# Block softmax attention: the running maximum's scan behind the last two block sums, low parts held back, one key projection in a pair's third slot

## The chip, the cores and the metric

One NeuronCore of one Trainium2 chip. The time is that of the device for one execution of the program, in microseconds (us), the median of the runs. Engines are named as the profile names them: PE is TensorE (PEld its weight loads), DVE is VectorE, ACT is ScalarE, POOL is GpSimd, SP is SyncE.

## What is computed

A model of four layers on x of shape (4, 1024, 128), each added to x after a layer norm: an attention with sigmoid scores, an expert layer, an attention in blocks with a softmax (16 heads of 64), the expert layer again. The change is in the third one, whose core is this, with key blocks of 64 for every head and row of queries:

```python
def step(carry, kv):
    o, m, l = carry
    s = jnp.einsum('bhnqd,bhkd->bhnqk', qb, kj) * scale
    m_new = jnp.maximum(m, s.max(axis=-1))
    p = jnp.exp(s - m_new[..., None])
    alpha = jnp.exp(m - m_new)
    l_new = alpha * l + p.sum(axis=-1)
    o_new = (alpha[..., None] * o + jnp.einsum('bhnqk,bhkd->bhnqd', p, vj)) / l_new[..., None]
    return ((o_new, m_new, l_new), None)
```

The output is divided by the running sum in every block, so the result is not that of a plain softmax, and the kernel needs the running maximum and the running sum after each of the 16 blocks of a row.

## The kernel before, in words

`block_softmax_attention` works on pairs of heads: 4 batches times 8 pairs give 32 pairs. A pair has four **slots** (`GPP`), called first to fourth here (r = 0 to 3 in the code, modulo 4), and there are 128 slots and four more at the end without scores. A slot has four **tiles** (k = 0 to 3, `GT`): two heads by two blocks of 128 queries, each tile 128 queries by all 1024 keys.

The engines run the same loop over slots, each with its own order written out by hand in a function `slot`:

- *TensorE* per tile: the scores of tile k (L2405: four matmuls, a high and a low part of the keys for each half of the keys) into one of two banks, then eight transpositions (`turn`, L2418) of the probabilities of the slot three back (`LAG`). After k=0 come the sixteen products with V of the slot before that (L2386), after k=1 the output projection (L2430) into the bank `misc`. The score of tile k waits until the exp of tile k-2 has emptied its bank (`prob_ready`); across slots this means that k=0 waits for the exp of k=2 of the slot before.
- For the next pair TensorE also projects queries and keys, in four pieces `u` = 0 to 3 (`qk_proj`, L2360), and values in two (`v_proj`, L2369), at the end of tiles k=2 and k=3. All go through `misc`, whose last reader each writer waits for (`misc_free`).
- *ScalarE* per tile: copies of the turned tiles (L2492), where there was a projection two copies of it (`high`, L2470 and L2471), then the exp of the score tile (L2507). After k=0 the exp of the falls of the maximum (L2512, `b_fall`), which waits for `gap_ready`, and then the copy of the accumulated output (L2486, `b_oT`), for which TensorE's output projection waits.
- *VectorE* per tile: block maxima (L2555), their negated maximum (L2563), block sums of tile k-2 (L2542). At k=0 it closes the slot before: scan of the running maximum (L2565), block sums of the tiles 2 and 3, the subtraction that gives the falls (L2569, which raises `gap_ready`), scan of the running sum (L2571), reciprocal (L2572). At k=1: the product with the falls (L2560), the update of X (L2578), the scan that makes the weights (L2585).
- *POOL*: at a slot's start the low parts of what was projected in the slot before (L2622, `low`), then four multiplications of probabilities by weights (L2628), which wait for `weight_ready`.
- *SP* is a queue in program order. For each pair: load hidden states and weights of the next, deal the high part of q, its low part, the high part of k, its low part (each waits for `high_only` or `qk_taken`), and in the first twelve pairs pieces of a clearing of the sorted rows (L624).

Beside this `BesideSlots` (`late`) spreads the router and sorter work of the next layer over three runs of 32 slots from slot 37 on: a transposition (`turn`) through `misc` at t=13 and t=17, a routing product (`route`) one tile later, a count at t=21. The slots of t=13, 17 and 21 are third slots of a pair. In the code

```python
    m_i = chain.mark(...)   # the instruction raises the chain's semaphore
    chain.wait(m_i)         # the engine waits until that one is complete
    chain.link(...)         # both at once
```

## Time and profile before

| | us |
|---|---|
| three runs: median (lowest to highest) | 2512.51 (2512.49 to 2518.15) |
| span of the profiled execution | 2524.1 |
| PE busy | 2303.2 (91%) |
| PEld busy | 1763.9 (70%) |
| DVE busy | 2215.7 (88%) |
| ACT busy | 1658.7 (66%) |
| POOL busy | 1477.1 (59%) |

The profiled execution was not timed apart from its profile: what it has of its own is its span, 2524.1 us from the first to the last instruction, 11.6 us above the median of the runs. The slots with scores run from 527 to 2206 us of it. "Busy" of PE counts matmuls that are pipelined, with ends that are modelled; where an engine is said to wait, read the distance between the starts of its instructions. In the timelines each row has start, duration, engine, line, operation, what it writes and reads, how many are merged, and in brackets the idle time before it and what ended that.

### The profile page before, as it was taken

The numbers are of one execution on the slowest core, as the hardware profiler recorded it, in microseconds if no ns is written. First come the engines' busy times: TensorE is split into PE (matmuls) and PEld (weight loads), VectorE is DVE, ScalarE is ACT, GpSimd is POOL, SyncE is SP. The second block draws the span as 40 slices with busy tenths as digits, with TensorE's granted clock in tenths as the row PEclk, the third lists the DMA queues.
The fourth block names the chain that finished last, engine by engine and source line by source line (L and its number), as shares of the span: only waits on it lengthen the run. The fifth ranks groups of instructions, "written<-read, shape, count | busy, mean of one in ns | idle before, by whom it ended". The sixth has DMA issues, their size and how long they took to land. (4 is left out here: it accounts for less than half of the span.)

```text
span 2524.1 us, 44143 instructions
## 1 busy us (share of the span) xinstructions
PE 2303.2 (91%) x14954; PEld 1763.9 (70%) x14954; DVE 2215.7 (88%) x4723; ACT 1658.7 (66%) x2901; POOL 1477.1 (59%) x1073
## 2 busy tenths in 40 slices
PE   5996699659999999999999999999999999957995
PEld 3553588537777777777777777777777777746884
DVE  6675688789999999999999999999999999956886
ACT  2464344367777777787877778777777887733443
POOL 1145344336667666667667767666876766653442
PEclk8997799879999999999999999999999999978997
DMA  8811566564344533444223332233322333006665
GB/s 202 228 63 49 172 211 208 170 167 118 85 97 102 131 94 84 101 112 105 63 62 87 92 86 62 62 79 79 99 71 63 79 86 72 5 27 190 205 212 187
DMA packets 169680, 281.89 MB, mean 112 GB/s; under 512 B 32972, under 2 KB 122962, under 8 KB 169456
## 3 DMA queue, kind: packets, MB, share of 16 engines
q1 hardware_dynamic: 160240, 260.11, 39.9%
q0 software_dynamic: 9216, 18.96, 2.2%
q8 instruction: 120, 1.97, 0.3%
q14 instruction: 104, 0.85, 0.1%
HBM read 118.94 MB, written 62.39 MB: 72 GB/s over the span
## 5 line engine op out<-in xcount | busy, mean ns | idle before, releaser
L2628 POOL TENSOR_TENSOR b_prob<-b_prob,b_weight 128x1024 f32<-128x1024 f32 x512 | 958.4, 1903 | 501.9 <-DVE b_weight L2585 501.2
L2555 DVE TENSOR_REDUCE b_bmax<-b_score 128x16 f32<-128x1024 f32 x512 | 621.5, 1214 | 44.8 <-PE b_score L2405 31.0
L2507 ACT ACTIVATE b_prob<-b_score,b_neg_m 128x1024 f32<-128x1024 f32 x512 | 581.1, 1135 | 75.1 <-DVE b_neg_m L2563 73.4
L2492 ACT ACTIVATE b_pT<-b_turn 128x512 f32<-128x512 f32 x1024 | 560.6, 609 | 70.2 <-PE b_turn L2418 62.7
L2542 DVE TENSOR_REDUCE b_bsum<-b_prob 128x16 f32<-128x1024 f32 x512 | 605.6, 1202 | 0.0
L2418 PE MATMUL b_turn<-ident,b_prob 128*128 128x128 f32 x4096 | 533.1, 273 | 4.7 <-ACT b_pT L2492 3.3
L2418 PEld LDWEIGHTS b_turn<-ident,b_prob 128*128 128x128 f32 x4096 | 478.6, 141 | 76.5 <-ACT b_pT L2492 4.2
L2405 PE MATMUL b_score<-b_KH,b_QS 128*128 128x512 f32 x1024 | 476.6, 465 | 21.2 <-ACT b_prob L2507 15.5
L2386 PE MATMUL b_acc<-b_pT,b_V 128*64 128x256 f32 x4096 | 470.3, 382 | 0.0
L2405 PE MATMUL b_score<-b_KL,b_QS 128*128 128x512 f32 x1024 | 406.0, 396 | 0.0
L2386 PEld LDWEIGHTS b_acc<-b_pT,b_V 128*64 128x64 f32 x4096 | 282.8, 137 | 150.7 <-issue 21.4
L1760 ACT ACTIVATE f_e_act<-f_e_x,f_e_w 128x256 f32<-128x256 f32 (+1 forms) x320 | 155.0, 484 | 234.6 <-DVE f_e_x L1816 210.7
L2405 PEld LDWEIGHTS b_score<-b_KH,b_QS 128*128 128x128 f32 x1024 | 194.6, 190 | 151.2 <-issue 103.5
L1816 DVE TENSOR_SCALAR f_e_x<-f_e_p,f_e_w 128x256 f32<-128x256 f32 (+1 forms) x320 | 162.5, 508 | 76.4 <-PE f_e_p L1708 42.0
L2405 PEld LDWEIGHTS b_score<-b_KL,b_QS 128*128 128x128 f32 x1024 | 195.5, 191 | 39.5 <-issue 12.8
L1708 PE MATMUL f_e_p<-f_e_zT,f_e_w 128*128 128x256 f32 (+1 forms) x640 | 181.8, 366 | 3.6 <-ACT f_e_zT L1755 1.1
L1709 PE MATMUL f_e_p<-f_e_zT,f_e_w 128*128 128x256 f32 (+1 forms) x640 | 177.6, 359 | 0.0
L2512 ACT ACTIVATE b_fall<-b_run_max 128x64 f32<-128x64 f32 x128 | 33.0, 258 | 214.9 <-DVE b_run_max L2569 205.2
L1782 POOL TENSOR_SCALAR f_e_hT<-f_e_hid 128x512 f32<-128x512 f32 (+1 forms) x80 | 44.7, 559 | 221.1 <-DVE f_e_hid L1824 221.1
L1773 POOL DMA_INDIRECT f_outputs<-f_e_y,f_e_dest x142 | 142.9, 1007 | 36.2 <-issue 36.2
L1824 DVE SCALAR_TENSOR_TENSOR f_e_hid<-f_e_p,f_e_w,f_e_act 128x256 f32<-128x256 f32 (+1 forms) x320 | 142.6, 446 | 2.3 <-ACT f_e_act L1760 1.6
L2565 DVE TENSOR_TENSOR_SCAN b_run_max<-b_first_low,b_bmax 128x64 f32<-128x64 f32 x128 | 144.5, 1129 | 0.0
(349 smaller groups left out, 2947.3 us busy)
## 6 DMA issues: line engine op xcount, KB each, us to landing
f_e_w<-f_weights SPq DMA_DIRECT2D x80, 776.0 KB
f_sorted<-zeros SPq DMA_DIRECT2D x172, 193.5 KB, 6.0
b_KH<-b_k_high SPq DMA_DIRECT2D x128, 256.0 KB, 4.2
b_KL<-b_k_low SPq DMA_DIRECT2D x128, 256.0 KB, 4.6
b_QS<-b_q_high SPq DMA_DIRECT2D x64, 256.0 KB, 3.8
b_QS<-b_q_low SPq DMA_DIRECT2D x64, 256.0 KB, 3.6
b_hb<-b_hT SPq DMA_DIRECT2D x31, 512.0 KB, 5.1
f_e_z<-f_sorted SPq DMA_DIRECT2D x62, 129.0 KB
```

Source lines behind the costliest of these rows:

```text
L1708: pe.matmul(p2[deep][:, 0:rows_of[t]], up_w(t, 1, c), zT[i][:, 0:rows_of[t]], start=True, stop=True).then_inc(x2_done, 1)
L1709: pe.matmul(p1[deep][:, 0:rows_of[t]], up_w(t, 0, c), zT[i][:, 0:rows_of[t]], start=True, stop=True).then_inc(up_done, 1)
L1760: act.activation(act2[c % 2][:, 0:rows_of[t]], x2[c % 2][:, 0:rows_of[t]], ACT.Silu, bias=bias(t, 1, c)).then_inc(act_ready, 1)
L1816: dve.tensor_scalar(x2[c % 2][:, 0:rows_of[t]], p2[(HC * i + c) % DEEP][:, 0:rows_of[t]], bias(t, 2, c), bias(t, 3, c), ALU.max, ALU.min). ...
L2386: last = pe.matmul(acc[h * HD:(h + 1) * HD, 0:QT * P], V[par][:, kt, h * HD:(h + 1) * HD], pT(g, kp)[h][:, kk * QT * P:(kk + 1) * QT * P], ...
L2405: last = pe.matmul(score[k % 2][:, c * HALF:(c + 1) * HALF], QS[par][h][:, q * P:(q + 1) * P], Kx[par][h][:, c * HALF:(c + 1) * HALF], sta ...
L2418: last = pe.transpose(turn[h][:, (kk * QT + q) * P:(kk * QT + q + 1) * P], prob[gr % 4][h * QT + q][:, (2 * k + kk) * P:(2 * k + kk + 1) * P],
L2492: act.activation(pT(g, k)[h][:], turn[h][:], ACT.Copy).then_inc(evac, 1)
L2507: act.activation(prob[r % 4][k][:], score[k % 2][:], ACT.Exp, bias=neg_m[r % 2][:, k:k + 1]).then_inc(prob_ready, 1)
L2542: dve.tensor_reduce(bsum[r % 2][:, k, :], prob[r % 4][k][:].rearrange("p (n c) -> p n c", c=KV_BLOCK), AX, ALU.add).then_inc(sum_ready, 1)
L2555: maxima = chain.mark(dve.tensor_reduce(bmax[r % 2][:, k, :], score[k % 2][:].rearrange("p (n c) -> p n c", c=KV_BLOCK), AX, ALU.max))
L2628: pool.tensor_tensor(tile, tile, weight[r % 2][:, k, :].unsqueeze(2).to_broadcast([P, NB, KV_BLOCK]), ALU.mult).then_inc(scaled, 1)
```

## The change

On VectorE the scan of the running maximum comes behind the two block sums, the scan of the running sum directly behind it, then the subtraction, then the reciprocal with a wait for the sum's scan. On POOL each low part waits for `gap_ready` of its slot. The fourth piece of the projection (the second half of the keys, u = 3) moves from the second slot's k=3 to the third slot's k=2, on TensorE, ScalarE and POOL, which now ask one table, `projected`. In the sorter's slots the routing product waits for the bank and the count moves from k=2 to k=3.

```diff
         if t in (13, 17) and k == 3:
+            misc_free()
             s.route(pe, n, half, self.misc)
             last_use[0] = (s.logits_taken, s.halves(n) + half + 1)
-        if t == 21 and k == 2:
+        if t == 21 and k == 3:
             misc_free()
             s.count(pe, n, self.misc)
...
         def projected(j, r, k, scores):
-            if k >= 2 and scores:
-                rr, n = r, k - 2
-            else:
+            if k < 2 or not scores:
                 return None
-            i, par = 2 * j + rr // GPP + 1, (rr // GPP + 1) % 2
+            i, par, n = 2 * j + r // GPP + 1, (r // GPP + 1) % 2, k - 2
             if i == PAIRS:
                 return None
-            return {0: ("qk", i, par, n), 1: ("qk", i, par, 2 + n), 2: None, 3: ("v", i, par, n)}[rr % GPP]
+            return {(0, 0): ("qk", i, par, 0), (0, 1): ("qk", i, par, 1), (1, 0): ("qk", i, par, 2), (2, 0): ("qk", i, par, 3),
+                    (3, 0): ("v", i, par, 0), (3, 1): ("v", i, par, 1)}.get((r % GPP, n))
...
-                        if k >= 2 and scores and 2 * j + par + 1 < PAIRS:
-                            i, nxt = 2 * j + par, (par + 1) % 2
-                            if r % GPP == 0:
-                                qk_proj(i + 1, nxt, k - 2)
-                            if r % GPP == 1:
-                                qk_proj(i + 1, nxt, k)
-                            if r % GPP == 3:
-                                v_proj(i + 1, nxt, k - 2)
+                        made = projected(j, r, k, scores)
+                        if made and made[0] == "qk":
+                            qk_proj(*made[1:])
+                        if made and made[0] == "v":
+                            v_proj(*made[1:])
...
                         if k == 0 and rest:
-                            m_i = chain.mark(dve.tensor_tensor_scan(flat(run_max), flat(first_low), flat(bmax[nr % 2]), 0.0, ALU.add, ALU.max))
                             block_sums(n, nr, GT - 2)
                             block_sums(n, nr, GT - 1)
+                            m_i = chain.mark(dve.tensor_tensor_scan(flat(run_max), flat(first_low), flat(bmax[nr % 2]), 0.0, ALU.add, ALU.max))
+                            dve.wait_ge(sum_ready, 4 * n + 4)
+                            l_i = chain.mark(dve.tensor_tensor_scan(flat(run_sum), flat(first_least), flat(bsum[nr % 2]), 1.0, ALU.mult, ALU.add))
                             chain.wait(m_i)
                             dve.tensor_tensor(run_max[:], run_max[:], neg_m[nr % 2][:].unsqueeze(2).to_broadcast([P, GT, NB]), ALU.add).then_inc(gap_ready, 1)
-                            dve.wait_ge(sum_ready, 4 * n + 4)
-                            chain.link(dve.tensor_tensor_scan(flat(run_sum), flat(first_least), flat(bsum[nr % 2]), 1.0, ALU.mult, ALU.add))
+                            chain.wait(l_i)
                             inverse = chain.mark(dve.reciprocal(flat(inv_l), flat(run_sum)))
...
                             if made and made[0] == "qk":
+                                pool.wait_ge(gap_ready, sl)
                                 low(made[1], made[3])
```

TensorE, from a pair's second slot k=2 to the start of its third slot, before (L2360 is a projection, L2405 the scores, L2418 the turned tiles):

```order
L2360 MATMUL b_misc<-b_hb,b_wqkv 128x512
L2405 MATMUL b_score<-b_KH,b_QS 128x512
L2405 MATMUL b_score<-b_KL,b_QS 128x512
L2405 MATMUL b_score<-b_KH,b_QS 128x512
L2405 MATMUL b_score<-b_KL,b_QS 128x512
L2418 MATMUL b_turn<-ident,b_prob 128x128 x8
L2360 MATMUL b_misc<-b_hb,b_wqkv 128x512
L2405 MATMUL b_score<-b_KH,b_QS 128x512
L2405 MATMUL b_score<-b_KL,b_QS 128x512
L2405 MATMUL b_score<-b_KH,b_QS 128x512
L2405 MATMUL b_score<-b_KL,b_QS 128x512
L2418 MATMUL b_turn<-ident,b_prob 128x128 x8
```

The same place in the change; it recurs in the third slot, where before there was no projection at all:

```order
L2360 MATMUL b_misc<-b_hb,b_wqkv 128x512
L2405 MATMUL b_score<-b_KH,b_QS 128x512
L2405 MATMUL b_score<-b_KL,b_QS 128x512
L2405 MATMUL b_score<-b_KH,b_QS 128x512
L2405 MATMUL b_score<-b_KL,b_QS 128x512
L2418 MATMUL b_turn<-ident,b_prob 128x128 x8
L2405 MATMUL b_score<-b_KH,b_QS 128x512
L2405 MATMUL b_score<-b_KL,b_QS 128x512
L2405 MATMUL b_score<-b_KH,b_QS 128x512
L2405 MATMUL b_score<-b_KL,b_QS 128x512
L2418 MATMUL b_turn<-ident,b_prob 128x128 x8
```

The projection between the turned tiles of k=3 and the next slot's scores is gone from the second slot.

VectorE, tile k=0 of any slot, before (a scan is listed as SCALAR_TENSOR_TENSOR here):

```order
L2563 TENSOR_REDUCE b_neg_m<-b_bmax 128x1
L2565 SCALAR_TENSOR_TENSOR b_run_max<-b_first_low,b_bmax 128x64
L2542 TENSOR_REDUCE b_bsum<-b_prob 128x16 x2
L2569 TENSOR_TENSOR b_run_max<-b_run_max,b_neg_m 128x64
L2571 SCALAR_TENSOR_TENSOR b_run_sum<-b_first_least,b_bsum 128x64
L2572 RECIPROCAL b_inv_l<-b_run_sum 128x64
L2555 TENSOR_REDUCE b_bmax<-b_score 128x16
```

and in the change:

```order
L2560 TENSOR_REDUCE b_neg_m<-b_bmax 128x1
L2539 TENSOR_REDUCE b_bsum<-b_prob 128x16 x2
L2564 SCALAR_TENSOR_TENSOR b_run_max<-b_first_low,b_bmax 128x64
L2566 SCALAR_TENSOR_TENSOR b_run_sum<-b_first_least,b_bsum 128x64
L2568 TENSOR_TENSOR b_run_max<-b_run_max,b_neg_m 128x64
L2570 RECIPROCAL b_inv_l<-b_run_sum 128x64
L2552 TENSOR_REDUCE b_bmax<-b_score 128x16
```

The first scan has moved behind the sums, and the subtraction behind both scans.

POOL over one pair in the change, with what each waits for:

```order
L2620 TENSOR_TENSOR b_q_low<-b_q_low,b_q_high 128x512 [waits b_high_ready,b_gap_ready] x2
L2626 TENSOR_TENSOR b_prob<-b_prob,b_weight 128x1024 [waits b_weight_ready] x4
L2620 TENSOR_TENSOR b_k_low<-b_k_low,b_k_high 128x512 [waits b_high_ready,b_gap_ready]
L2626 TENSOR_TENSOR b_prob<-b_prob,b_weight 128x1024 [waits b_weight_ready] x4
L2620 TENSOR_TENSOR b_k_low<-b_k_low,b_k_high 128x512 [waits b_high_ready,b_gap_ready]
L2626 TENSOR_TENSOR b_prob<-b_prob,b_weight 128x1024 [waits b_weight_ready] x8
```

Before, both low parts of the keys stood together at the start of the third slot and waited for `high_ready` alone; now the second one stands in the fourth.

## Rows read from the trace of the kernel before

**Rows 1.** Windows of five pairs: each engine's busy us (count), PEclk, DMA share, GB/s.

```profile
527.09:580.81 53.72, 37.30 (x137) 25.61 (x137) 44.84 (x88) 35.24 (x57) 25.59 (x17) 0.81 0.60 159
632.53:684.28 51.75, 51.51 (x363) 39.34 (x362) 49.16 (x77) 40.24 (x67) 34.91 (x21) 1.00 0.44 103
1151.28:1203.68 52.40, 52.40 (x375) 40.62 (x374) 50.29 (x84) 40.86 (x68) 37.22 (x22) 1.00 0.31 75
1256.78:1310.93 54.15, 53.04 (x367) 39.75 (x366) 52.95 (x91) 39.85 (x67) 34.97 (x21) 1.00 0.30 73
2153.93:2204.98 51.05, 48.02 (x337) 36.11 (x336) 50.19 (x82) 37.46 (x64) 32.26 (x21) 1.00 0.02 6
```

**Rows 2.** Instructions on the tile of the running maximum: its scan.

```profile
L2565 DVE TENSOR_TENSOR_SCAN b_run_max<-b_first_low,b_bmax x128: 280/1168/1558, 543.1 to 2207.4; 128x64 f32<-128x64 f32 x128
```

**Rows 3.** Timeline of POOL, third slot of pair 2.

```profile
662.01 2.52 POOL L2622 TENSOR_TENSOR b_k_low<-b_k_low,b_k_high 128x512 fp32r<-128x512 f32 x2
667.74 7.49 POOL L2628 TENSOR_TENSOR b_prob<-b_prob,b_weight 128x1024 f32<-128x1024 f32 x4 [3.20 <-DVE b_weight L2585]
```

**Rows 4.** Timeline of VectorE, second slot and start of the fourth, pair 2.

```profile
656.03 0.17 DVE L2563 TENSOR_REDUCE b_neg_m<-b_bmax 128x1 f32<-128x16 f32 x1
...
674.21 1.17 DVE L2565 TENSOR_TENSOR_SCAN b_run_max<-b_first_low,b_bmax 128x64 f32<-128x64 f32 x1
675.30 2.32 DVE L2542 TENSOR_REDUCE b_bsum<-b_prob 128x16 f32<-128x1024 f32 x2
677.53 0.21 DVE L2569 TENSOR_TENSOR b_run_max<-b_run_max,b_neg_m 128x64 f32<-128x64 f32 x1
677.67 0.28 DVE L2571 TENSOR_TENSOR_SCAN b_run_sum<-b_first_least,b_bsum 128x64 f32<-128x64 f32 x1
677.98 0.55 DVE L2572 RECIPROCAL b_inv_l<-b_run_sum 128x64 f32<-128x64 f32 x1
```

**Rows 5.** Timeline of ScalarE, second and fourth slot of pair 2.

```profile
657.48 1.12 ACT L2507 ACTIVATE b_prob<-b_score,b_neg_m 128x1024 f32<-128x1024 f32 x1
...
677.78 0.26 ACT L2512 ACTIVATE b_fall<-b_run_max 128x64 f32<-128x64 f32 x1 [2.34 <-DVE b_run_max L2569]
```

**Rows 6.** Timeline of TensorE, second to fourth slot of pair 2.

```profile
657.23 1.03 PE L2418 MATMUL b_turn<-ident,b_prob 128*128 128x128 f32 x8
...
658.74 0.61 PE L2405 MATMUL b_score<-b_KH,b_QS 128*128 128x512 f32 x1
...
665.50 1.04 PE L2418 MATMUL b_turn<-ident,b_prob 128*128 128x128 f32 x8
...
666.73 0.47 PE L2405 MATMUL b_score<-b_KH,b_QS 128*128 128x512 f32 x1
...
667.74 1.03 PE L2418 MATMUL b_turn<-ident,b_prob 128*128 128x128 f32 x8
668.53 0.48 PE L2405 MATMUL b_score<-b_KH,b_QS 128*128 128x512 f32 x1
...
669.54 1.03 PE L2418 MATMUL b_turn<-ident,b_prob 128*128 128x128 f32 x8
670.66 0.47 PE L2405 MATMUL b_score<-b_KH,b_QS 128*128 128x512 f32 x1
...
677.27 1.03 PE L2418 MATMUL b_turn<-ident,b_prob 128*128 128x128 f32 x8
...
678.89 0.48 PE L2405 MATMUL b_score<-b_KH,b_QS 128*128 128x512 f32 x1
```

**Rows 7.** Timeline of SP's queue, pair 2: the next pair's last load.

```profile
675.46 0.43 SPq L2267 DMA_DIRECT2D b_wqkv<-in_L_attn_b_Wv  x1
```

**Rows 8.** Timeline of TensorE, a third slot with sorter work.

```profile
1187.37 0.60 PE L972 MATMUL b_misc<-ident,b_l_rows 128*128 128x128 f32 x4
```

**Rows 9.** Timeline of ScalarE, the same slot.

```profile
1188.10 0.60 ACT L1005 ACTIVATE b_l_xfT<-b_misc 128x512 f32<-128x512 f32 x1
```

**Rows 10.** DMA issues of the page: KB each, median us from issue to landing.

```profile
b_KL<-b_k_low SPq DMA_DIRECT2D x128, 256.0 KB, 4.6
```

## The prediction

> **What bounds the kernel now.** I read the page first, then the busy times of single pairs of heads, then the timelines of one undisturbed pair on every engine. Below, "slot" is one group of four score tiles (k = 0 to 3), and a head pair has four slots, first to fourth. The page's first part puts both TensorE and VectorE near full over the whole span; the average decides nothing between them. The windows do. An undisturbed pair takes 51.75 us, with TensorE busy 51.51 and VectorE 49.16 at full clock [rows 1]. There are 14 such pairs out of 32 (they last 51.72 to 51.75). The pairs in which the sorter of the next stage puts extra work on VectorE last 51.7 to 54.2; the first pair and the last differ: there TensorE is busy 37.30 of 53.72 and 48.02 of 51.05, and VectorE sets the pace [rows 1]. So in the middle TensorE is the bound, and a faster VectorE is worth only the moments in which TensorE waits for it.
>
> What VectorE loses is plain. Its scan of the running maximum (64 elements) takes 0.28 us at best and 1.17 in the median, up to 1.56 [rows 2]. The scan at 674.21 ends at 675.38, 0.15 after POOL's four multiplications end, 667.74 + 7.49 = 675.23 [rows 3, 4]; I read this as the scan waiting for the POOL instruction that is running. With the median at four times the least [rows 2], nearly every slot has it.
>
> **Where TensorE waits in an undisturbed pair.** Two places, read as the distance from the first transposition (turn) of a tile to the next work. Fourth slot, score tile k=0: 669.54 to 670.66 is 1.12, where the same step unhindered, 667.74 to 668.53, takes 0.79: 0.33 lost, behind two tiles without a projection, in which TensorE runs ahead of VectorE. Fourth slot, k=1: from 677.27 to 678.89 is 1.62 against 1.23 (665.50 to 666.73): 0.39 lost [rows 6]. There the output projection waits for ScalarE, which waited 2.34 for the maximum's subtraction [rows 5]. Together 0.72 us of 51.75.
>
> **The change, part by part.**
>
> 1. *Scan behind the block sums.* Before, scan start to sums is 1.09, the sums 2.23, then 0.14 to the sum's scan and 0.31 (it waits for its own result) to the reciprocal [rows 4]. Behind the sums the POOL multiplications are over: they end 1.0 after the scan's present start here, 1.4 at most (1.56 less 0.15), and the sums last 2.23. The scan then costs its minimum, about 0.2 start to start; the subtraction fills the sum scan's wait. Saved: 1.09 - 0.20 + 0.1 = 1.0 us per slot on VectorE. The subtraction ends 2.23 + 0.2 + 0.2 + 0.2 = 2.85 behind the present start of the scan instead of 3.53 (677.53 + 0.21 - 674.21): 0.7 earlier, for ScalarE too. This removes both waits above: -0.72 per pair.
>
> 2. *Low parts held back.* POOL's low parts (two in 2.52, so 1.26 us each [rows 3]) start after the subtraction instead of right behind the multiplications. They no longer lie beside the scans. POOL waits 3.2 us there anyway until the weights' scan; a low part started there is done first. Queued behind this wait on POOL are the four multiplications, whose readers come two slots later: nothing. What they meet next on VectorE is the multiplication by the falls, about 2.3 us behind the subtraction; two low parts last 2.6. By the Trainium skill, SBUF — State Buffer, section "SBUF: two separate sides", a GpSimd operation and a VectorE operation with two SBUF inputs exclude each other for a whole instruction. By that rule the multiplication would wait in the second slot; that speaks against this part. No row of before has this multiplication beside POOL. From the scan's rows I bound its loss by 0 and 0.3 us in each of 31 slots (0 to 9 us); I take 0, because VectorE will be idle there with 1.0 us saved per slot, and TensorE is the bound.
>
> 3. *Fourth key/query projection from the second slot's k=3 to the third slot's k=2.* TensorE's work is the same. What moves is what covers ScalarE. The chain is projection, two ScalarE copies, exp of tile k=2, score tile k=0 of the next slot (it shares the bank). In the second slot the exp runs 657.48 to 658.60, and the score follows at 658.74 [rows 5, 6]. That is not VectorE's doing: the exp's operand, the negated maximum, was ready at 656.03 + 0.17, 1.28 earlier [rows 4]. Today the second projection (0.85) stands in between and covers it. Without it TensorE is free 0.79 behind the turn at 657.23, at 658.02, and waits until 658.74: **0.72 lost**. The third slot gets the same pattern, a projection at k=2 and nothing at k=3: another 0.72. So a pair gains 0.72 and loses 1.44: +0.72. Ends: 0 (were the exp to come 0.7 sooner) and 0.95, the lag seen where VectorE is late too; I take the row of the very place.
>
>    Over 14 undisturbed pairs: 14 x 0.72 = +10.1.
>
> 4. *Sorter pairs.* In six third slots the bank that takes the projection is used by the sorter's transposition at k=2. The projection now has to wait for ScalarE's copy of it, which runs 1188.10 to 1188.70 [rows 9]; TensorE had been through with the four transpositions 0.44 behind 1187.37 [rows 8], at 1187.8: 0.9, with the 0.14 of latency seen above and the longer way to the exp 1.1. In three of these pairs (52.40 long, TensorE busy 52.40 [rows 1]) nothing was lost before: 0.72 + 1.1 less 0.1 makes 3 x 1.7 = +5.1. In three more the old 0.72 goes: 3 x 1.1 = +3.3. The three pairs of 54.15 have VectorE busy 52.95 and TensorE idle 1.11, against 0.24 [rows 1]; that goes, and the sorter's matmuls (now at k=3) cover the third slot's wait: about -1.2 each, -3.5. Seven further pairs are up to 1.3 longer than an undisturbed one, partly by work and partly by waits behind VectorE; with those gone and 0.72 come I take -0.2 each, -1.4 (0 to -4).
>
> 5. *Ends.* In the last pair, which has no projection, TensorE is idle 3.0 [rows 1] and VectorE's 1.0 counts nearly whole in four slots: -3.5 (2 to 4). In the first, three slots follow VectorE: -2.5 (1 to 3).
>
> 6. *SP's queue.* The key's low parts are complete a slot later; behind them in SP's queue stand the clearing of the sorted rows (in 12 pairs) and the next pair's loads. Before, the second low part ends at 664.53, 19.75 ahead of the next pair's start at 684.28; the last weight load is issued at 675.46 [rows 1, 3, 7], 10.93 later, and lands some 4.6 behind that, as large transfers do [rows 10]: 15.5. Now the low part follows the fourth slot's subtraction. That ends at 677.74 today, 6.5 ahead of the next pair; 0.7 earlier by item 1; 1.0 earlier because the slot's VectorE lag goes (the scan starts 3.55 behind the score's start at 670.66, where tile and maximum need 2.5); 0.4 less for the wait that leaves the slot: 7.8. The low part ends 1.35 behind it, 6.5 ahead. The K parts land 0.5 + 4.6 after it: in time by 1.4. The weights land 9.0 into the next pair; their first use is at (678.89 - 670.66 - 0.39) + 1.01 + 0.87 = 9.7. I cost it at nothing, covered by 0.7 us; without that cover each late us costs 12.
>
> **Sum.** 10.1 + 5.1 + 3.3 - 3.5 - 1.4 - 3.5 - 2.5 = +7.6, say +7.5 us. The profiled execution spans 2524.1 us and would span 2531.6. That execution is 11.6 above the median of the three runs, 2512.5; the same difference on the median gives **2520.0**. A measurement of this kernel can tell about 0.3%, 7.5 us, from no change, so the forecast lies at the edge of it.
>
> **Rivals.**
>
> *The relief wins (faster).* If the exp of tile k=2 does come earlier, since ScalarE is less held up, the 1.44 shrinks. With half of it (0.72) undisturbed pairs break even: 30 x 0.72 = 21.6 less than the sum above, with the sorter pairs partly covered: 7.5 - 18 = -10.5, about 2502; with none the sum is -0.72 x 30 - 6 at the ends, less some 0.5 for each of 16 sorter pairs, about 2477. For it: VectorE is 95% busy and is relieved of 4 us in 51.75. Against it: 1.28 us lay between the ready operand and the exp in every undisturbed second slot. It decides once the exp ends 0.4 us nearer to the turn. Chance 0.20.
>
> *The weights come late (slower).* The margin of item 6 is 0.7 us and transfers scatter by 1 to 2 us. With 1.5 us in 12 pairs +18 comes on top: 2537. Against it: the transfers ahead are the same. It decides once the loads land 9.7 behind the pair's start. Chance 0.09.
>
> *The projections wait as I say, but VectorE's relief saves less* (the second slot's multiplication held 0.3, the 0.39 partly staying): +9 to +15 on top, 2530. Chance 0.07. That the scan stays blocked, so that the change doesn't do what it says: +0.72 more per pair, 2542; the sums are longer than POOL's remainder everywhere I looked. Chance 0.02.
>
> **Numbers.** The forecast's case has 0.62, its own spread 2511 to 2528 from the ends of items 3 to 5; it lies about half within 0.3% (0.31) and half above (0.31). The slower rivals add 0.18 above; the relief gives 0.14 faster and 0.06 within. Faster 0.14, same 0.37, slower 0.49. The range that holds 8 in 10 reaches into the rivals on both sides, to a full half of the relief and to the late weights: 2498 to 2535.
>
> **What would show it.** Right: the scan's median at 0.28; the VectorE waits of ScalarE's fall under 1.7; an undisturbed pair of about 52.5 us; score tile k=0 of the third and fourth slot starting 1.5 behind the turn, 0.14 behind the end of an exp. Wrong: those at 0.8; pairs near 51.0; the first projection of a pair waiting for a weight load; the scan still ending with a POOL instruction.

## The result, and the profile after

| | before | after |
|---|---|---|
| median of the runs, us (lowest to highest) | 2512.5 (2510.9 to 2518.2) | 2534.2 (2533.4 to 2536.4) |
| ratio after to before | | 1.0092 [1.0077, 1.0107] |
| span of the profiled execution | 2524.1 | 2531.5 |
| start to the first score | 527.1 | 520.6 |
| pairs 0 to 30, first score to last pair | 1626.8 | 1650.1 |
| start of the last pair to the end | 370.2 | 360.9 |

The change makes the kernel slower by 21.7 us. The two spans are not to be subtracted: a second profile of the kernel before spans 2514.2, with 527.7, 1625.7 and 360.8 us in its three parts. What the first one had of its own lay for the most part behind the last scores (370.2 against 360.8). The part ahead of the first score, which no kernel here changes, varies from 521 to 528. So the middle part, pairs 0 to 30, is compared below: +23 to +24 us. The page of the kernel after:

```profile
PE 2296.5 (91%) x14954; PEld 1761.0 (70%) x14954; DVE 2148.0 (85%) x4723; ACT 1675.8 (66%) x2901; POOL 1481.1 (59%) x1073
...
L2552 DVE TENSOR_REDUCE b_bmax<-b_score 128x16 f32<-128x1024 f32 x512 | 626.0, 1223 | 142.7 <-PE b_score L2405 120.8
```

VectorE's work fell by 67.7 us (from 2215.7), and with that nothing was won: it now sits idle 142.7 us before its block maxima, most of it for TensorE's scores. The same two kinds of pair as in [rows 1], pair 2 and pair 12, and the last pair with scores (to the start of its last block maxima, as in [rows 1]), in the same columns:

```profile
626.90:679.36 52.46, 51.53 (x363) 39.35 (x362) 46.39 (x77) 40.78 (x67) 35.04 (x21) 1.00 0.41 101
1151.50:1205.66 54.16, 52.90 (x375) 40.68 (x374) 47.86 (x84) 41.32 (x68) 37.17 (x22) 1.00 0.41 104
...
2170.67:2218.32 47.65, 46.85 (x339) 36.09 (x337) 45.64 (x83) 38.35 (x65) 31.15 (x20) 1.00 0.02 7
```

An undisturbed pair takes 52.46 where it took 51.75; TensorE's busy time hardly moved and VectorE's fell from 49.16 to 46.39. The last pair takes 47.65 where it took 51.05, 3.4 less. The scan of the running maximum, for [rows 2]:

```profile
L2564 DVE TENSOR_TENSOR_SCAN b_run_max<-b_first_low,b_bmax x128: 279/281/1320, 540.6 to 2223.0; 128x64 f32<-128x64 f32 x128
```

Its median is its minimum, 0.28 us. TensorE from the second to the fourth slot of pair 2, for [rows 6], and ScalarE beside the first of these waits, for [rows 5]:

```profile
651.58 1.03 PE L2418 MATMUL b_turn<-ident,b_prob 128*128 128x128 f32 x8
653.09 0.47 PE L2405 MATMUL b_score<-b_KH,b_QS 128*128 128x512 f32 x1 [0.47 <-ACT b_prob L2504]
...
664.62 1.03 PE L2418 MATMUL b_turn<-ident,b_prob 128*128 128x128 f32 x8
666.11 0.47 PE L2405 MATMUL b_score<-b_KH,b_QS 128*128 128x512 f32 x1 [0.45 <-ACT b_prob L2504]
```

```profile
650.85 0.60 ACT L2467 ACTIVATE b_k_high<-b_misc 128x512 fp32r<-128x512 f32 x1 [0.21 <-PE b_misc L2360]
651.35 0.59 ACT L2468 ACTIVATE b_k_low<-b_misc 128x512 f32<-128x512 f32 x1
651.82 1.12 ACT L2504 ACTIVATE b_prob<-b_score,b_neg_m 128x1024 f32<-128x1024 f32 x1
```

The score that opens the third slot starts 1.51 behind the turn, 0.15 behind the end of the exp (651.82 + 1.12 = 652.94). The one that opens the fourth slot does so too, 666.11 - 664.62 = 1.49. Unhindered the step is 0.79 [rows 6]: 0.72 and 0.70 lost. In front of the exp stand the projection's two copies, and the operand of the exp had been ready since:

```profile
650.38 0.17 DVE L2560 TENSOR_REDUCE b_neg_m<-b_bmax 128x1 f32<-128x16 f32 x1
```

which is 650.55, 1.27 before the exp begins.

**Where the 23.3 us of the middle came from**, pair by pair (starts of the first scores): 12 of the 14 undisturbed pairs +0.71 each, the other two (1 and 16) +1.75 and +1.89; pairs 12, 20 and 28 +1.76 each; 13, 21, 29 +1.05; 14, 22, 30 -0.22; 15 and 23 +2.77 and +2.37; 24 +1.38; 10, 17, 18, 26 about -0.6 each; the first pair -0.9. Three of these figures belong to the first profile of the kernel before and not to the change: in its second profile pair 17 takes 51.75 (53.07 in the first) and pair 24 51.74 (52.25), as the undisturbed ones do, and the first pair 54.51 (53.72). Against that profile pair 17 loses 0.72, pair 24 1.89 like pair 16, and the first pair gains 1.7. So besides a steady loss in the undisturbed pairs there are jumps around the sorter's slots.

### The profile page after: what moved, and what is told of

It reads as the page before. It is cut to its first block and busy times, and to the rows that moved or that the text cites. A ratio compares the mean times of both kernels' runs of the same rounds, so it can differ in the third digit from the quotient of the medians.

```text
span 2531.5 us, 44272 instructions
## 1 busy us (share of the span) xinstructions
PE 2296.5 (91%) x14954; PEld 1761.0 (70%) x14954; DVE 2148.0 (85%) x4723; ACT 1675.8 (66%) x2901; POOL 1481.1 (59%) x1073
## 5 line engine op out<-in xcount | busy, mean ns | idle before, releaser
L2552 DVE TENSOR_REDUCE b_bmax<-b_score 128x16 f32<-128x1024 f32 x512 | 626.0, 1223 | 142.7 <-PE b_score L2405 120.8
L2418 PE MATMUL b_turn<-ident,b_prob 128*128 128x128 f32 x4096 | 530.6, 272 | 3.3 <-ACT b_pT L2489 3.3
L2418 PEld LDWEIGHTS b_turn<-ident,b_prob 128*128 128x128 f32 x4096 | 476.6, 140 | 74.8 <-ACT b_pT L2489 3.0
L2405 PE MATMUL b_score<-b_KH,b_QS 128*128 128x512 f32 x1024 | 483.8, 472 | 47.4 <-ACT b_prob L2504 37.8
L2405 PE MATMUL b_score<-b_KL,b_QS 128*128 128x512 f32 x1024 | 406.0, 396 | 0.0
L2405 PEld LDWEIGHTS b_score<-b_KH,b_QS 128*128 128x128 f32 x1024 | 194.2, 190 | 172.0 <-issue 129.6
L2405 PEld LDWEIGHTS b_score<-b_KL,b_QS 128*128 128x128 f32 x1024 | 195.2, 191 | 46.3 <-issue 20.4
L1774 POOL DMA_INDIRECT f_outputs<-f_e_y,f_e_dest x142 | 142.7, 1005 | 36.3 <-issue 36.3
L2620 POOL TENSOR_TENSOR b_k_low<-b_k_low,b_k_high 128x512 fp32r<-128x512 f32 x64 | 82.4, 1287 | 126.2 <-DVE b_run_max L2568 126.1
L2620 POOL TENSOR_TENSOR b_q_low<-b_q_low,b_q_high 128x512 fp32r<-128x512 f32 x64 | 80.4, 1277 | 115.8 <-DVE b_run_max L2568 90.4
L2360 PE MATMUL b_misc<-b_hb,b_wqkv 128*128 128x512 f32 x250 | 131.5, 608 | 14.5 <-DMA b_wo<-in_L_attn_b_Wo 5.3
```

The costliest lines, as they stand in the source:

```text
L2405: last = pe.matmul(score[k % 2][:, c * HALF:(c + 1) * HALF], QS[par][h][:, q * P:(q + 1) * P], Kx[par][h][:, c * HALF:(c + 1) * HALF], sta ...
L2418: last = pe.transpose(turn[h][:, (kk * QT + q) * P:(kk * QT + q + 1) * P], prob[gr % 4][h * QT + q][:, (2 * k + kk) * P:(2 * k + kk + 1) * P],
L2552: maxima = chain.mark(dve.tensor_reduce(bmax[r % 2][:, k, :], score[k % 2][:].rearrange("p (n c) -> p n c", c=KV_BLOCK), AX, ALU.max))
L2620: pool.tensor_tensor(whole, whole.bitcast(F32), high.bitcast(F32), ALU.subtract).then_inc(qk_taken, 1)
```

## The experiments

Each ratio is to the kernel before on the same chip. "Middle" is the time from the first score to the last pair's start, taken from one profiled execution of each kernel, and "undisturbed" the length of pair 2. First the parts of the change apart, and the kernel before again.

### The projection put back

```diff
-            return {(0, 0): ("qk", i, par, 0), (0, 1): ("qk", i, par, 1), (1, 0): ("qk", i, par, 2), (2, 0): ("qk", i, par, 3),
+            return {(0, 0): ("qk", i, par, 0), (0, 1): ("qk", i, par, 1), (1, 0): ("qk", i, par, 2), (1, 1): ("qk", i, par, 3),
```

with the sorter's route and count as before. Scan and held low parts stay.

> The change with the fourth projection put back to the second slot's k=3 (scan behind the sums and low parts held back stay). Theory (lost cover): the 1.44 us of waits per pair at the third and fourth slot's start shrink to the old 0.33, so an undisturbed pair takes 51.36 (51.75 less the 0.39 at the output projection), the waits of 1.2 to 1.7 us for late K parts in pairs 15, 16, 23 and 24 go, and the time is 2500 us (2493 to 2507). Rival (the held low parts cost it, by what is late behind them): pairs stay at 52.2 or more and the time at 2525 or more.

Measured: 2501.4 us, 0.9958 [0.9941, 0.9974]; middle 1618.4, undisturbed 51.38. Both were expected (2500, 51.36). Without the move the rest of the change is a gain of 10 us.

### The move alone

```diff
+                            m_i = chain.mark(dve.tensor_tensor_scan(flat(run_max), flat(first_low), flat(bmax[nr % 2]), 0.0, ALU.add, ALU.max))
                             block_sums(n, nr, GT - 2)
                             block_sums(n, nr, GT - 1)
-                            m_i = chain.mark(dve.tensor_tensor_scan(flat(run_max), flat(first_low), flat(bmax[nr % 2]), 0.0, ALU.add, ALU.max))
...
-                                pool.wait_ge(gap_ready, sl)
```

The scan of the sum too stands where it stood before.

> The kernel before with the projection's move alone (scan in its old place, low parts not held). Theory (lost cover): undisturbed pairs of 52.5 to 52.9 us, 2530 us (2524 to 2540). Rival (VectorE and the held parts decide): 2515 or less, pairs at 51.8.

Measured: 2535.5 us, 1.0099 [1.0080, 1.0117]; middle 1649.9, undisturbed 52.47, last pair 51.05 as before. The move alone makes as large a loss as the whole change. It also shows that the scan's gain does not simply add to it: with the scan's median at 0.90 us the undisturbed pair is as long as in the change, and the wait at the output projection is gone here too (turn to next score 1.24 and 1.23, the unhindered 1.23 of [rows 6]).

### The scan alone

The projection put back as in the first, and the low parts' wait removed.

> The kernel before with the scan's new place alone (low parts not held, projection in its old place). Theory: in first and fourth slots the scan takes 0.28, in second and third slots it starts beside the low parts and ends with them, about 0.3 to 1.2; an undisturbed pair 51.36, since its waits at the fourth slot are unaffected by that; time 2500 (2493 to 2508). Rival (the scan needs the holding): pairs as before, 51.75, and 2508 or more.

Measured: 2487.6 us, 0.9905 [0.9889, 0.9922]; middle 1609.6, undisturbed 51.36. Faster than both kernels, and below the range expected (2493 to 2508): the same 2500 had been expected with the low parts held and without. Against the first experiment only the held low parts are gone: 8.8 us of the middle, of which 6.5 in pairs 14, 15, 22, 23 and 30 and 1.4 in the first. In the trace one wait of an undisturbed pair is left, at the opening of the fourth slot. TensorE, VectorE and ScalarE of pair 2 there:

```profile
666.42 1.03 PE L2417 MATMUL b_turn<-ident,b_prob 128*128 128x128 f32 x8
667.54 0.47 PE L2404 MATMUL b_score<-b_KH,b_QS 128*128 128x512 f32 x1
```

```profile
664.82 1.23 DVE L2551 TENSOR_REDUCE b_bmax<-b_score 128x16 f32<-128x1024 f32 x1 [0.28 <-PE b_score L2404]
666.08 0.17 DVE L2559 TENSOR_REDUCE b_neg_m<-b_bmax 128x1 f32<-128x16 f32 x1
```

```profile
666.28 1.12 ACT L2503 ACTIVATE b_prob<-b_score,b_neg_m 128x1024 f32<-128x1024 f32 x1
```

The step is 1.12, the very figure of before [rows 6], though VectorE had to wait for TensorE ahead of it (0.28 idle). It had to in the kernel before as well:

```profile
667.94 1.22 DVE L2555 TENSOR_REDUCE b_bmax<-b_score 128x16 f32<-128x1024 f32 x1 [0.28 <-PE b_score L2405]
```

So it is the tile's own chain: maximum, its negation, exp, score. Relief for VectorE does not shorten it; work for TensorE in between would cover it.

### The kernel before again

> The kernel before, unchanged, for a second profile. Theory: its first profiled execution was some 12 us long outside the slots with scores. The new one spans about 2510 with the first score at 520 us instead of 527, and the same 1626.8 us from the first score to the last pair. Rival: the execution differs inside these slots, which then take more or less than 1626.8.

Measured: 2510.2 us, 0.9997 [0.9988, 1.0007]; its middle, 1625.7, is within 1.1 us of the first profile's. The expectations of 520 for the part ahead of the first score and of 2510 for the span were missed by 8 and by 4: what varies there is not the change.

### The exp ahead of the copies

Then the change's losses. If the move loses because two copies stand ahead of the exp, turning them round must give the 0.7 back in both slots.

```diff
-                        if made and made[0] == "qk":
+                        later = made and r % GPP in (1, 2)
+                        if made and made[0] == "qk" and not later:
                             high(made[1], made[3])
...
                             act.activation(prob[r % 4][k][:], score[k % 2][:], ACT.Exp,
                                            bias=neg_m[r % 2][:, k:k + 1]).then_inc(prob_ready, 1)
+                        if later:
+                            high(made[1], made[3])
```

> The changed kernel with one swap on ScalarE: in the second and third slots the exp of tile k=2 comes before the two copies of the projection, not behind them. Theory (the exp waits for the projection through ScalarE's order): the two waits of 0.70 per pair go, an undisturbed pair takes 51.06, and the time falls by 30 to 40 us from 2534, to 2499 (2493 to 2506). Rival (the move costs by something else, a bank or the deals): pairs stay within 0.3 of 52.46 and the time above 2525.

Measured: 2512.2 us, 0.9987 [0.9974, 0.9999]; middle 1626.5, undisturbed 51.09. TensorE and ScalarE of pair 2 at the opening of the third slot:

```profile
652.97 1.04 PE L2418 MATMUL b_turn<-ident,b_prob 128*128 128x128 f32 x8
653.76 0.48 PE L2405 MATMUL b_score<-b_KH,b_QS 128*128 128x512 f32 x1
```

```profile
651.95 1.12 ACT L2505 ACTIVATE b_prob<-b_score,b_neg_m 128x1024 f32<-128x1024 f32 x1
652.97 0.59 ACT L2467 ACTIVATE b_k_high<-b_misc 128x512 fp32r<-128x512 f32 x1
```

The step is back at 0.79, at the fourth slot too (665.30 to 666.09), and the pair 1.4 us shorter: the mechanism is shown. The time is 13 above the expected 2499: the gain came in the undisturbed pairs, and the pairs around the sorter's work hardly won; why these did not was not traced for this kernel. Pairs 13, 21 and 29 take 54.1 as in the change, 14 and 22 54.2, and 16 takes 54.5.

### POOL's order

In the change the sorter's work stands ahead of the low part in POOL's program; here it stands behind.

```diff
                     sl = 8 * j + r
-                    late.pool(pool, sl)
                     if sl > 0:
...
                                 low(made[1], made[3])
+                    late.pool(pool, sl)
```

> The changed kernel with one swap on POOL: a slot's low part stands ahead of the sorter's work there (numbers and indirect DMAs), not behind it. Theory (the scatters hold up the key's last low part, and the next pair's score waits for its transfer): pairs 15, 16, 23 and 24 lose 1.1 to 1.6 us each, all others stay, 5 us less from the first score to the last pair: 1645 instead of 1650.1. Rival: the waits of the values' projection there have another cause, and the pairs stay.

Measured: 2529.3 us, 1.0056 [1.0038, 1.0074]; middle 1645.1, 5.0 less than in the change, all of it in pairs 15, 16, 23 and 24 (1.57, 1.15, 1.17 and 1.16), as expected. The cause stands in the trace of the kernel after: POOL in the fourth slot of pair 15, VectorE beside it, SP's queue behind it, and TensorE in this slot and at the start of pair 16:

```profile
1357.61 0.14 POOL L918 IOTA b_l_rows<- 128x8 f32 x1
1358.04 1.08 POOL L945 DMA_INDIRECT f_sorted<-b_l_rows,b_l_slots  x1 [0.29 <-POOL b_l_rows L918]
...
1361.96 0.96 POOL L945 DMA_INDIRECT f_sorted<-b_l_rows,b_l_slots  x1 [0.30 <-issue]
1362.94 1.28 POOL L2620 TENSOR_TENSOR b_k_low<-b_k_low,b_k_high 128x512 fp32r<-128x512 f32 x1
```

```profile
1362.28 2.04 DVE L2557 TENSOR_TENSOR b_inv_l<-b_inv_l,b_fall 128x64 f32<-128x64 f32 x1
```

```profile
1364.26 0.46 SPq L2279 DMA_DIRECT2D b_KL<-b_k_low  x1
```

```profile
1364.79 1.16 PE L2369 MATMUL b_misc<-b_wqkv,b_hb 128*128 128x128 f32 x8 [0.56 <-DVE X L2576]
...
1369.16 0.47 PE L2405 MATMUL b_score<-b_KH,b_QS 128*128 128x512 f32 x1 [0.53 <-issue]
```

Four scatters, 5.3 us from the first row to the low part's start, hold back the K low part: it starts 8.60 behind the opening of its slot (1354.34), and 5.47 behind it with POOL's order turned. The time is lost by two ways. The multiplication by the falls stands beside scatter and low part until 1364.32, 0.09 behind the end of the low part: 2.04 us where it takes 0.22 in most slots. The update of X comes behind it, and the projection of the values waits for that: 1.60 from the turn at 1363.19 to 1364.79, against 0.87 unhindered, 0.73 lost. This is the larger part of the loss in pairs 16, 23 and 24, where the multiplication takes 2.01 to 2.02. The rest is the transfer of the low part: of its four pieces the second lands at 1369.07, and the first score of pair 16 starts 0.09 later, 1.58 behind its turn instead of 0.81. With POOL's order turned the low part runs ahead of the scatters, the multiplication takes 0.21 in all four slots, and neither wait is left:

```profile
1362.13 1.29 POOL L2620 TENSOR_TENSOR b_k_low<-b_k_low,b_k_high 128x512 fp32r<-128x512 f32 x1 [2.15 <-DVE b_run_max L2568]
1363.37 0.15 POOL L918 IOTA b_l_rows<- 128x8 f32 x1
```

### The low parts not held

```diff
                             if made and made[0] == "qk":
-                                pool.wait_ge(gap_ready, sl)
                                 low(made[1], made[3])
```

> The changed kernel without the wait for the gap on POOL. Theory (held low parts collide with the sorter's operations of two inputs on VectorE): pairs 14, 22 and 30 lose about 1.5 us each and 15 and 23 about 0.9, undisturbed pairs stay at 52.46, about 1642 us from the first score to the last pair; the time 2526. Rival (the holding protects the scan): undisturbed pairs get longer and the time is 2534 or more.

Measured: 2526.0 us, 1.0050 [1.0031, 1.0069]; middle 1641.8, 8.2 less than in the change (2526 and 1642 were expected): 1.3 in each of pairs 14, 22 and 30, 1.5 and 1.2 in 15 and 23, 1.4 in the first, 1.0 in the second; the undisturbed ones stay at 52.46, and three others (11, 19, 27) are 0.3 longer. What the wait did is seen in the second slot of pair 15 of the kernel after. POOL, VectorE, TensorE:

```profile
1332.35 2.52 POOL L2620 TENSOR_TENSOR b_q_low<-b_q_low,b_q_high 128x512 fp32r<-128x512 f32 x2 [2.31 <-DVE b_run_max L2568]
```

```profile
1332.66 1.06 DVE L1212 TENSOR_TENSOR b_l_per_tile<-b_l_prefix,b_l_per_tile 128x64 f32<-128x64 f32 x1
1333.76 1.20 DVE L1213 TENSOR_TENSOR b_l_per_tile<-b_l_per_tile,l_place 128x64 f32<-128x64 f32 x1
```

```profile
1337.47 1.12 PE L2360 MATMUL b_misc<-b_hb,b_wqkv 128*128 128x512 f32 x2 [0.69 <-DVE X L2576]
...
1341.32 0.47 PE L2405 MATMUL b_score<-b_KH,b_QS 128*128 128x512 f32 x1 [0.93 <-ACT b_prob L2504]
```

The low parts end at 1332.35 + 1.26 = 1333.61 and at 1334.87; the two sorter operations beside them end at 1333.72 and 1334.96, each 0.1 behind. With the low parts not held the same two operations take, in that kernel,

```profile
1337.58 0.16 DVE L1212 TENSOR_TENSOR b_l_per_tile<-b_l_prefix,b_l_per_tile 128x64 f32<-128x64 f32 x1
1337.78 0.23 DVE L1213 TENSOR_TENSOR b_l_per_tile<-b_l_per_tile,l_place 128x64 f32<-128x64 f32 x1
```

So 1.9 us of VectorE were lost there, and the same in pair 23. In pairs 14, 22 and 30 three other sorter operations on VectorE stand so: about 0.87, 1.20 and 1.06 us held, 0.23, 0.23 and 0.16 not held. Without the hold the low parts hit the scan instead (0.96 in pair 15), which costs once what the pair of operations cost twice. The rule of the Trainium skill that the prediction quotes (SBUF — State Buffer, "SBUF: two separate sides") is borne out by these rows: each of the two-input operations ends 0.1 behind the POOL operation that was running.

### All but the hold

The last three edits at once: exp first, POOL's order, no hold.

> The changed kernel without the wait on POOL, with both swaps (exp ahead of the copies in the second and third slots, low parts ahead of the sorter's work). Theory: undisturbed pairs at 51.0, six waits of about 1 us for the transposition's copy in pairs 12, 13, 20, 21, 28 and 29 stay; against the scan's new place alone (2487.6) that gives -0.36 in 17 pairs and +1.1 in six: 2488 (2482 to 2494). Rival: ScalarE's later copies hold up the bank of the projections, pairs at 51.5 or more, 2500.

Measured: 2497.4 us, 0.9933 [0.9911, 0.9954]; middle 1611.1, undisturbed 51.07. The three repairs take back 39 us of the middle, and the moved projection is no longer a clear loss, though not a gain either: the scan alone has 1609.6. The expected 2488 was missed by 9, again in the sorter's pairs: 12 and 13 take 53.4 and 53.9, against 52.4 and 53.1 with the scan alone. In those third slots the projection waits for the bank, whatever ScalarE's order: 0.79 for the copy of the sorter's transposition in this kernel (at 1176.06), and the same in the kernel after, pair 12:

```profile
1187.41 0.60 PE L972 MATMUL b_misc<-ident,b_l_rows 128*128 128x128 f32 x4
1188.80 1.12 PE L2360 MATMUL b_misc<-b_hb,b_wqkv 128*128 128x512 f32 x2 [0.79 <-ACT b_l_xfT L1005]
```

### The move only where it pays

The runs so far say: the scan everywhere, no hold, the move with the exp ahead only in pairs without a bank to share. The sorter's route and count stand as before.

```diff
+        MOVED = tuple(range(11)) + (18, 26)
...
-            return {(0, 0): ("qk", i, par, 0), (0, 1): ("qk", i, par, 1), (1, 0): ("qk", i, par, 2), (2, 0): ("qk", i, par, 3),
+            moved = i - 1 in MOVED
+            return {(0, 0): ("qk", i, par, 0), (0, 1): ("qk", i, par, 1), (1, 0): ("qk", i, par, 2), ((2, 0) if moved else (1, 1)): ("qk", i, par, 3),
...
+                        later = made and r % GPP in (1, 2) and made[1] - 1 in MOVED
```

> The scan behind the sums in all slots, no held low part; the fourth projection in the third slot, with the exp ahead of the copies, only while pairs 0 to 10, 18 and 26 run, in the others in the second slot with the copies ahead as before. Theory (the move lost only its cover, and with the exp first the third slot's projection covers TensorE better than the scan alone does: pairs of 51.07 in the all-but-hold run against 51.36 in the scan-alone run): pairs 1 to 9 at 51.07, pair 0 some 1.7 shorter, pairs 10, 18 and 26 at 51.5, the rest as with the scan alone. First score to last pair 1609.6 - 1.7 - 9 x 0.29 - 3 x 0.6 = 1603.5, span about 2486 against the scan-alone kernel's 2488 to 2493, median 5 to 6 below it. Rival (the 51.07 needs POOL's changed order, or the mix brings waits of its own where the two kinds of pair meet): pairs at 51.36 or over, no gain on the scan alone.

> The kernel with the scan's part alone once more, for an interval on the same chip as the mixed one. The first time 2487.59 at a ratio of 0.9905 [0.9889, 0.9922]; first score to last pair 1609.6, undisturbed pairs 51.36. If that gain is real it comes again within the interval, if it was that chip's it does not.

Measured, both on one chip: the mixed kernel 2487.4 us, 0.9899 [0.9886, 0.9913], middle 1604.0, pairs 1 to 9 at 51.04 to 51.09; the scan alone again 2492.9 us, 0.9920 [0.9907, 0.9934], middle 1610.3, pairs 1 to 9 at 51.36. The scan's gain comes again, within its first interval. The mixed kernel is 1.0% below the kernel before and 5.5 us below the scan alone (5 to 6 expected, middle 1604.0 against 1603.5). The ranges of these two just overlap (2482.6 to 2490.8, 2489.6 to 2495.8), and so do the intervals; the surer sign is the middle, 1604.0 against 1609.6 and 1610.3, with each pair in which the move is kept shorter. The windows of pair 2, mixed and scan alone:

```profile
625.90:677.00 51.10, 51.10 (x363) 39.29 (x362) 46.99 (x77) 40.56 (x67) 34.90 (x21) 1.00 0.44 104
```

```profile
629.40:680.80 51.40, 51.31 (x364) 39.39 (x362) 47.67 (x77) 40.63 (x67) 34.93 (x21) 1.00 0.42 103
```

TensorE has no wait left in the mixed kernel's pair.

The middle part of all of them (us), with ScalarE's and POOL's order as in the change:

| scan | projection | low parts | middle |
|---|---|---|---|
| as before | as before | as before | 1626.8, 1625.7 |
| behind the sums | as before | as before | 1609.6, 1610.3 |
| behind the sums | as before | held | 1618.4 |
| as before | moved | as before | 1649.9 |
| behind the sums | moved | as before | 1641.8 |
| behind the sums | moved | held | 1650.1 |

The scan is worth 16 without the move and 8 with it; the move costs 24 without the scan's part and 32 with it; the hold costs 8 to 9 either way.

## Why the prediction was right and wrong

The sign was called likeliest, the size was not: +7.5 us was forecast and +21.7 measured. 2534.2 lies 14 above the forecast of 2520.0, just inside the range of 2498 to 2535. The mechanism that the sum is built on, the lost cover of item 3, was right; two terms put at nothing were not. Item 2 priced the held low parts at 0, and they cost 8.2. And no item asked what stands ahead of the fourth slot's low part in POOL's own queue: the sorter's scatters, which cost 5.0. The predicted span, 2531.6, meets the measured 2531.5 by accident only, since the profiled execution it was built on was long behind the last scores. In the middle part +11.1 was forecast (the sum without the last pair's 3.5) and +23.3 came. One small sum is off: item 1's 2.23 + 0.2 + 0.2 + 0.2 is 2.83, not 2.85, which changes nothing.

**Item 3 held**, and carries the change. The waits came in both slots, 0.72 and 0.70, from copies in front of the exp, with the operand ready 1.27 earlier (1.28 forecast); the undisturbed pair was to be 52.47 and is 52.46. The exp-first kernel showed the cause by taking it away.

**Item 1 had the right sum and a wrong reason.** "This removes both waits" is not what happened. The 0.33 at the fourth slot's opening is no lag of VectorE, which sits idle 0.28 for TensorE just ahead of it in the kernel before already; the scan alone leaves it untouched and wins 0.39 a pair. In the change that place carries the projection's 0.70 instead. And the 0.39 would have gone without the scan, as the move alone shows (52.47): it seems that VectorE catches up in the waits of 0.7. The 1.0 us of VectorE saved per slot thus buys nothing in the undisturbed pairs of the change and 0.39 in each by itself; with the move in, its 8 us come in the other pairs of the middle, and 3.4 in the last one. Item 5 had 3.5 for that.

**Item 4 held in its first half**: 1.76 for 1.7 and 1.05 for 1.1. The second half failed. The three pairs of 54.15 were to give 3.5 and gave 0.7, the seven others 1.4 and lost 4.2; there item 2's hold (1.2 to 1.5 in each of five pairs) and POOL's queue came on top. Two of the seven, 17 and 24, were longer in that one profile alone and are undisturbed pairs in the second. The first pair gave 0.9 for 2.5, and without the hold it is 1.4 shorter; it differs by 0.8 between the two profiles of the kernel before.

**Item 2 was the step that failed most.** Its price of 0, between ends of 0 and 9, was chosen because VectorE would be idle and TensorE the bound. It measured 8.2. That this lies within the ends is luck, for they were reckoned for another meeting: the low parts with the multiplication by the falls in 31 second slots. That one came in the second slot of the first pair alone (1.18 us); in pair 2 the multiplication starts at 648.02, where the low parts end at 648.05. What the held low parts hit were the sorter's two-input operations, which stand directly behind the reciprocal, in pairs where VectorE is not idle. The argument for the lower end looked at an undisturbed pair only.

**Item 2 said of POOL "Queued behind this wait on POOL are the four multiplications [...]: nothing". What stands ahead was not asked.** In fourth slots of four pairs the sorter's scatters come before the low part in program order: 5.0 us in all. There the multiplication by the falls did meet the low part, for 1.8 us each time. This comes with the move, which put a low part into the fourth slot, and not with the hold: with the projection put back and the low parts held pair 16 takes 51.36, and with the move and no hold 53.68. Item 6 followed the K low part from VectorE's subtraction alone, and left POOL's own queue out. In the pairs without sorter work its reckoning stood: K was in time. The weights were late once, in pair 1, by 0.8, and only where move and hold are both in (with either missing pair 1 is as long as pair 2):

```profile
584.09 1.10 PE L2360 MATMUL b_misc<-b_hb,b_wqkv 128*128 128x512 f32 x2 [0.81 <-DMA b_wqkv<-in_L_attn_b_Wv]
```

**The pieces of the miss**, against the forecast: the hold in pairs 14, 15, 22, 23 and 30 +6.6, the scatters +5.0, the late weights +1.0, the hold in the first pair +1.4 make 14.0 for a miss of 12.2. The rest, -1.8, is spread over the pairs that item 4 took together, and was not traced further.

**The rivals.** The relief did not win: the exp did not come 0.4 nearer to the turn in any undisturbed pair. Late weights decided in one pair of twelve. The scan did not stay blocked (median 0.28). The projections waited as item 3 says, but what was added came from the sorter's pairs and not from the second slot's multiplication or the 0.39, so 2534 meets the third rival's 2530 by another way.

## What to carry to other kernels

When a piece of work is moved from one place to another, ask on each engine it touches what it covered where it was and what it stands in front of where it goes: here one projection covered two copies and an exp on ScalarE, and 0.7 us appeared at both ends, while turning exp and copies round made the same move worth its while in the pairs without sorter work. A step moved or held back on an engine meets what is queued there in the rarer iterations, not in the typical one; look up each kind of iteration in the order of that engine, ahead of the step as well as behind it. And waits are not additive: a wait that one part of a change removes may be gone already because another part introduced a longer one, so price the parts both alone and together.

## What was not expected of the hardware

A VectorE operation of 0.16 us took 1.06 beside a running POOL operation, and the next one, of 0.23, took 1.20 beside the POOL operation after it: two small operations in a row each lost the remainder of one. The price of such a meeting is per operation met, and depends on how the lengths interlock.

The multiplication by the falls took its 0.21 us beside a scatter of POOL when the low part had run ahead of the scatters, and 2.01 to 2.04 when it started during the last scatter with the low part directly behind: it ended with a low part that, by the profile, began 0.6 to 0.7 us after it. Why the later one went first stays open.

The part ahead of the first score, which is the same in all these kernels, took 520.6 us in one profile and 528.3 in another. That is as much as the smallest effects looked for, and why it varies stays open.
